# Contiguous weight blocks in DRAM: another layout for w_gv and for the spilled ternary w_out

## The chip, the cores and the metric

The kernel runs on one Trainium2 chip, on 8 cores at once. Each core handles one sequence of the batch and reads the same weights; the cores don't exchange data. Time is device time in microseconds of the slowest core. Engines: TensorE (PE, with its weight loads PEld), VectorE (DVE), ScalarE (ACT), GpSimd (POOL) and SyncE (SP). Each core has 16 DMA engines. In this kernel SP, ACT and POOL issue DMAs, each on its own queue.

## What is computed

A complex linear recurrence (256 states, 2048 steps, width 2048) with a residual and a layer norm, then a gated feed-forward layer with quantized activations and ternary weights, and another layer norm. What matters here is the feed-forward layer:

```python
def _weight_quant(w):
    s = jnp.clip(jnp.mean(jnp.abs(w)), 1e-05)
    q = jnp.clip(jnp.round(w / s), -1.0, 1.0) * s
def _L0_ffn_ref(x, norm_w, w_gv, w_out):      # w_gv 16384 x 2048, w_out 2048 x 8192
    h = _rmsnorm(x, norm_w)
    gv = _bitlinear(h, w_gv)                  # act_quant(h) @ weight_quant(w_gv).T
    value, gate = jnp.split(gv, 2, axis=-1)
    h = value * jax.nn.silu(gate)
    return residual + _bitlinear(h, w_out)
```

The scale of each weight matrix is the mean of its absolute values, so each matrix is read once in full for the scale and again to be quantized.

## The kernel before

All activations are kept transposed: features on the 128 partitions, time along the row. The program is one straight list per engine. Each DMA and instruction waits by semaphore for the last writer and the readers of the regions (2 KB granules) that it touches, and an engine handles its list strictly in the order in which the Python code emits it. A DMA's wait stands in the queue of the engine that issues it.

**Scales.** `emit_abs_chunk` (line 393) loads 1 MB in float32 through ACT's queue, alternately into WOF and WR, and ACT sums the absolute values. The 128 chunks of w_gv (`wgv_chunk`, line 385: 128 rows of 8 KB, 64 KB apart in DRAM) are spread over the recurrence and the first layer norm (0 to about 1400 us). The 64 chunks of w_out (128 rows of 8 KB, one contiguous megabyte) stand in pairs 0 to 15 of the first product, four in each.

**First product** (lines 760 to 880, about 1411 to 4010 us). It goes over 64 pairs p; each pair has 128 value features and 128 gate features. `wload(p, side, sl)` (line 722) brings 2048 x 128 float32 weights, 1 MB, into one of four slots of P2 through SP's queue: each partition takes 16 pieces of 512 bytes. `wquant` (line 729) turns a slot into ternary bf16 with two Sign activations on ACT (lines 732 and 736) and an addition on DVE (line 740). While pair p multiplies, wload and wquant prepare p + 1; a slot is free again when its two signs are done. A pair has two halves of time, th 0 in psA and th 1 in psB, with 64 matmuls each. After each half DVE scales value and gate (lines 797 and 802), ACT does silu (line 807), DVE multiplies (line 810), and POOL's queue writes the result to h2sp (line 835). ACT's order within a pair is: silu of th 0, four signs for pair p + 1, silu of th 1, and then what the pair carries besides: four abs chunks of w_out (pairs 0 to 15), nothing (16 and 49 to 63), or two calls of `emit_wout_prep` (17 to 48). One such call (line 744) loads 128 rows of w_out (1 MB) into WOF through ACT's queue, makes two signs of it (lines 747 and 750), adds them on DVE (line 754) into WOQ (half of P3), and writes WOQ to the DRAM tensor wq2sp through POOL's queue (line 758). WOF and WOQ are single buffers.

**Second product** (`d_mm`, line 964, about 4010 us to the end). It goes over four quarters q of 512 time steps, each with two halves seg of the 8192 hidden features. d_mm has 8 groups dg of 256 output features, and a group has 4 blocks of 16 matmuls. Each block loads its weights from wq2sp into one of two slots of WR through POOL's queue (line 976): 128 partitions x 8 rows of 512 bytes. A slot is free when its block's matmuls have ended. `d_chain` (line 938) loads one tile of h2sp through SP's queue and quantizes it in six DVE instructions; 32 of them prepare a seg and are emitted among the groups of the d_mm before. With seg 1 each group is followed by an epilogue: DVE and POOL add up and scale (lines 1019 to 1029) beside loads of x1sp and writes of z2sp on ACT's queue, and PE forms the sums for the layer norm (lines 1041 and 1054). When a quarter is complete, `d_rowsL` and 16 times `d_apply_a` (line 1085, two POOL instructions and a write on POOL's queue) are emitted behind the 32 chains of the next d_mm with seg 0.

## Time and profile before

| | us |
|---|---|
| plain runs, median of 2 (6303.96 and 6308.45) | 6306.21 |
| the profiled execution, slowest core | 6224.15 |
| its span (core 1) | 6222.6 |
| spans of its cores | 5947.3 to 6222.6 |
| mean granted TensorE clock by core | 0.796 to 0.809 of full speed |

| stage on core 1 | from, us | to, us |
|---|---|---|
| recurrence, first layer norm, scale of w_gv | 0 | 1411 |
| first product, pairs 0 to 16 | 1411 | about 2180 |
| pairs 17 to 48 | about 2180 | about 3600 |
| pairs 49 to 63 | about 3600 | 4010 |
| second product and last layer norm | 4010 | 6223 |

The profile is one execution on the chip, read on its slowest core. In the chain of work each row is a start, a duration and what the time went to; for a DMA, the tensors name its target and source. "P" stands for the tensors P1, P2 and P3 together, since numbers are left out. An idle time in square brackets in a timeline stands before the instruction, with what ended it.

### The profile page before, as it was taken

What the parts mean: (1) busy time and instruction counts of PE and PEld (TensorE: products, weight loads), DVE (VectorE), ACT (ScalarE), POOL (GpSimd) and SP (SyncE); (2) the same over time, 40 slices, a digit from 0 to 9 for tenths busy, and PEclk for the clock granted to TensorE, in tenths of its full rate; (3) what the DMA queues carried; (4) which work ended last, traced back from release to release, by engine and by line L of the source; (5) the groups of instructions that cost most, each with busy time, mean ns of one, the idle gap of its engine ahead of it and who ended that gap; (6) DMA issues with size and microseconds to landing.
All of it is one profiled execution on the core that took longest, in us unless ns stands there. A gap on an engine that the chain in (4) does not pass through costs nothing.

```text
span 6222.6 us, 43701 instructions; the slowest of 8 cores (5947.3 to 6222.6 us)
## 1 busy us (share of the span) xinstructions
PE 3503.7 (56%) x13489; PEld 1343.4 (22%) x13489; DVE 2563.9 (41%) x3497; ACT 1403.9 (23%) x1134; POOL 712.2 (11%) x805
## 2 busy tenths in 40 slices
PE   1224232107667676767676789737773674476274
PEld 0100000003222232323232334312221221122121
DVE  1333665472222233333323244486573466157100
ACT  2222212223433334343434333200000000000000
POOL 0110000000000000000000000001112221311314
PEclk9757666558888888888888899869886887788586
DMA  8232534555555444444444434124442443344333
GB/s 221 85 107 86 164 123 164 172 180 161 156 158 155 133 131 125 136 130 137 129 126 130 137 91 98 40 65 119 127 125 84 122 124 91 112 123 114 92 104 103
DMA packets 457454, 774.78 MB, mean 125 GB/s; under 512 B 24412, under 2 KB 323583, under 8 KB 423943
## 3 DMA queue, kind: packets, MB, share of 16 engines
q10 hardware_dynamic: 64512, 318.80, 15.0%
q1 hardware_dynamic: 323880, 209.87, 14.5%
q0 software_dynamic: 68832, 243.32, 13.0%
q8 instruction: 110, 1.80, 0.1%
q14 instruction: 120, 0.98, 0.1%
HBM read 662.83 MB, written 117.44 MB: 125 GB/s over the span
## 4 chain that ended last, share of the span: by engine, by line
DMA 38%; PE 21%; DVE 15%; ACT 11%; issue 9%; POOL 5%; DVEq 1%; ACTq 0%; POOLq 0%; SPq 0%
DMA WOF<-woutT 13%; PE psA L987 6%; DMA WR<-wgvT 5%; DMA WOF<-wgvT 5%; PE psA L785 4%; DMA WR<-wq2sp 4%; PE psB L785 4%; ACT HBF L736 3%; DMA CBF<-h2sp 3%; DMA wq2sp<-P 3%; DMA WR<-woutT 3%; ACT P L747 2%; ACT WR L750 2%; DMA CBF<-x1sp 2%; DVE HBF L797 2%
## 5 line engine op out<-in xcount | busy, mean ns | idle before, releaser
L987 PE MATMUL psA<-P,WR 128*128 128x512 bf16 x3072 | 766.1, 410 | 505.7 <-DMA WR<-wq2sp 400.5
L785 PE MATMUL psA<-P,CBF 128*128 128x512 bf16 x2048 | 510.2, 410 | 333.5 <-DVE CBF L740 323.9
L785 PE MATMUL psA<-P,MNA 128*128 128x512 bf16 x2048 | 506.9, 408 | 297.0 <-DVE MNA L740 287.4
L987 PEld LDWEIGHTS psA<-P,WR 128*128 128x128 bf16 x3072 | 309.0, 103 | 995.8 <-issue 710.7
L785 PE MATMUL psB<-P,MNA 128*128 128x512 bf16 x2048 | 457.4, 379 | 9.6
L785 PE MATMUL psB<-P,CBF 128*128 128x512 bf16 x2048 | 457.4, 379 | 9.6
L754 DVE TENSOR_TENSOR P<-P,WR 128x2048 bf16<-128x2048 bf16 x64 | 78.4, 1225 | 815.0 <-ACT WR L750 815.0
L785 PEld LDWEIGHTS psA<-P,CBF 128*128 128x128 bf16 x2048 | 210.9, 104 | 631.4 <-issue 440.2
L976 POOL DMA_DIRECT2D WR<-wq2sp x256 | 228.0, 891 | 1018.2 <-PE psA L987 731.6
L785 PEld LDWEIGHTS psA<-P,MNA 128*128 128x128 bf16 x2048 | 209.8, 103 | 592.5 <-issue 399.2
L400 ACT ACTIVATE WOF<-WOF 128x2048 f32<-128x2048 f32 x96 | 183.5, 1911 | 511.0 <-DMA WOF<-woutT 267.2
L810 DVE TENSOR_TENSOR CBF<-CBF,HBF 128x1024 bf16<-128x1024 f32 x128 | 156.8, 1225 | 338.3 <-ACT HBF L807 338.3
L747 ACT ACTIVATE P<-WOF,colS 128x2048 bf16<-128x2048 f32 x64 | 128.2, 2003 | 691.7 <-DMA WOF<-woutT 453.5
L987 PE MATMUL psB<-P,WR 128*128 128x512 bf16 x1024 | 246.1, 399 | 56.9 <-DMA WR<-wq2sp 56.3
L1049 ACT ACTIVATE P<-Z2S 128x512 f32<-128x512 f32 x64 | 40.4, 631 | 1016.4 <-DVE Z2S L1019 567.4
L400 ACT ACTIVATE WR<-WR 128x2048 f32<-128x2048 f32 x96 | 183.4, 1911 | 357.8 <-DMA WR<-wgvT 251.2
L835 POOL DMA_DIRECT2D h2sp<-CBF x128 | 69.5, 543 | 1670.2 <-DVE CBF L810 1497.8
L785 PEld LDWEIGHTS psB<-P,MNA 128*128 128x128 bf16 x2048 | 197.8, 98 | 264.1 <-issue 39.3
L785 PEld LDWEIGHTS psB<-P,CBF 128*128 128x128 bf16 x2048 | 197.6, 97 | 264.3 <-issue 39.3
L736 ACT ACTIVATE HBF<-P,colS 128x2048 bf16<-128x2048 f32 x128 | 254.4, 1987 | 0.0
L807 ACT ACTIVATE HBF<-HBF 128x1024 f32<-128x1024 f32 x128 | 135.2, 1056 | 514.7 <-DVE HBF L797 514.7
L1019 DVE TENSOR_TENSOR Z2S<-psA,P 128x512 f32<-128x512 f32 x48 | 33.0, 687 | 423.9 <-PE psA L987 423.9
(217 smaller groups left out, 4125.4 us busy)
## 6 DMA issues: line engine op xcount, KB each, us to landing
P<-wgvT SPq DMA_DIRECT2D x128, 1024.0 KB
WR<-wq2sp POOLq DMA_DIRECT2D x256, 512.0 KB, 5.2
WOF<-woutT ACTq DMA_DIRECT2D x96, 1024.0 KB, 9.5
WOF<-wgvT ACTq DMA_DIRECT2D x64, 1024.0 KB, 4.9
WR<-wgvT ACTq DMA_DIRECT2D x64, 1024.0 KB, 4.8
h2sp<-CBF POOLq DMA_DIRECT2D x128, 256.0 KB, 4.1
WR<-woutT ACTq DMA_DIRECT2D x32, 1024.0 KB, 4.9
wq2sp<-P POOLq DMA_DIRECT2D x64, 512.0 KB, 3.3
```

What stands on the lines that cost most here:

```text
L400: b.op("scalar", lambda s, slot=slot, buf=buf: s.activation(buf, buf, AF.Abs, accum_out=slots[:, slot:slot + 1]), reads=breg, writes=breg ...
L736: b.op("scalar", lambda s, sl=sl, SGa=SGa: s.activation(SGa, WV[:, sl * 2048:(sl + 1) * 2048], AF.Sign, bias=colS[:, 0:1]), reads=R("P2", ...
L747: b.op("scalar", lambda s: s.activation(WOQ[:, 0:2048], WOF[:], AF.Sign, bias=colS2[:, 1:2]), reads=R("WOF", 0, 2048) + [("colS2", 0)], wr ...
L750: b.op("scalar", lambda s: s.activation(WR[:, 2048:4096], WOF[:], AF.Sign, bias=colS2[:, 0:1]), reads=R("WOF", 0, 2048) + [("colS2", 0)], ...
L754: b.op("vector", lambda v: v.tensor_tensor(WOQ[:, 0:2048], WOQ[:, 0:2048], WR[:, 2048:4096], OP.add), reads=R("P3", 2048, 3072) + R("WR", ...
L785: sv=sv, last=last: t.matmul(PS[:, (vg * 2 + tq) * 512:(vg * 2 + tq + 1) * 512], WQap(sv + vg)[:, a * 128:(a + 1) * 128], P1[:, a * T + th ...
L797: b.op("vector", lambda v, PS=PS, th=th: v.tensor_tensor(GS[:, 0:1024], PS[:, 1024:2048], dqa1rep[:, th * 1024:(th + 1) * 1024], OP.mult), ...
L807: b.op("scalar", lambda s: s.activation(SIL[:, 0:1024], GS[:, 0:1024], AF.Silu), reads=R("HBF2", 0, 2048, es=2), writes=R("HBF2", 2048, 40 ...
L810: b.op("vector", lambda v, hsl=hsl: v.tensor_tensor(H2T[:, hsl * 1024:(hsl + 1) * 1024], T2[:, 0:1024], SIL[:, 0:1024], OP.mult), reads=R( ...
L835: b.dma("gpsimd", lambda g, p=p, th=th, hsl=hsl: g.dma_start(out=h2sp_t[:, p, th * 1024:(th + 1) * 1024], in_=H2T[:, hsl * 1024:(hsl + 1) ...
L976: b.dma("gpsimd", lambda g, d0=d0, gj=gj, sl=sl: g.dma_start(out=WR[:, sl * 2048:(sl + 1) * 2048].rearrange("p (j c) -> p j c", j=8), in_= ...
L987: seg=seg, PSm=PSm: t.matmul(PSm(ds), WR[:, sl * 2048 + jj * 256 + ds * 128: sl * 2048 + jj * 256 + (ds + 1) * 128], P1[:, seg * 16384 + j ...
```

## The change

Two tensors in DRAM get another order, and the three DMAs that touch them another access pattern. The host hands over w_gv as 128 blocks, one for each wload, in which a partition's 16 x 128 values lie side by side; a block is one contiguous megabyte. The abs chunks of w_gv read the same blocks. wq2sp is ordered by output group dg, then by block of 8 row tiles, then by partition, so that a WR load of d_mm reads a contiguous 512 KB with 4 KB for each partition. In turn, the write of emit_wout_prep, so far 128 rows of 4 KB, spreads each partition's row over the 8 groups, 512 bytes each, with 4 MiB from group to group. No instruction is added or taken away, and no queue, buffer, wait or order changes.

```diff
-    wgvT_h = nc.dram_tensor("wgvT", [D, 2 * OH], F32, kind="ExternalInput").ap()
+    wgvL_h = nc.dram_tensor("wgvL", [128, 128, DT, 128], F32,
+                            kind="ExternalInput").ap()
...
-    wq2sp = nc.dram_tensor("wq2sp", [OH, D], BF16, kind=ik).ap()
+    wq2sp = nc.dram_tensor("wq2sp", [8, 8, 128, 8, 256], BF16, kind=ik).ap()
...
     def wgv_chunk(ci):
-        return wgv4[ci // 8][:, ci % 8, :]
+        return wgvL_h[ci].rearrange("p a o -> p (a o)")
...
     def wload(p, side, sl):
-        ocol = p * 128 + (0 if side == 0 else OH)
-        b.dma("sync", lambda s, ocol=ocol, sl=sl: s.dma_start(
+        blk = side * 64 + p
+        b.dma("sync", lambda s, blk=blk, sl=sl: s.dma_start(
             out=WV[:, sl * 2048:(sl + 1) * 2048].rearrange("p (a o) -> p a o", a=DT),
-            in_=wgvT_t[:, :, ocol:ocol + 128]),
+            in_=wgvL_h[blk]),
             writes=R("P2", sl * 2048, (sl + 1) * 2048))
...
         b.dma("gpsimd", lambda g, j=j: g.dma_start(
-            out=wq2_t[:, j, 0:2048], in_=WOQ[:, 0:2048]),
+            out=wq2sp[:, j // 8, :, j % 8, :].rearrange("g p c -> p g c"),
+            in_=WOQ[:, 0:2048].rearrange("p (g c) -> p g c", g=8)),
             reads=R("P3", 2048, 3072), writes=[("wq2sp", j)])
...
-                b.dma("gpsimd", lambda g, d0=d0, gj=gj, sl=sl: g.dma_start(
+                b.dma("gpsimd", lambda g, dg=dg, gj=gj, sl=sl: g.dma_start(
                     out=WR[:, sl * 2048:(sl + 1) * 2048].rearrange(
                         "p (j c) -> p j c", j=8),
-                    in_=wq2_t[:, gj:gj + 8, d0 * 128:(d0 + 2) * 128]),
+                    in_=wq2sp[dg, gj // 8]),
...
-    wgvT = np.ascontiguousarray(np.asarray(L0_ffn_w_gv).T)
+    wgvT = np.asarray(L0_ffn_w_gv).T
+    wgvL = np.ascontiguousarray(
+        wgvT.reshape(DT, 128, 128, 128).transpose(2, 1, 0, 3))
```

## Rows read from the trace of the kernel before

**Rows 1.** Windows: stretch, length, PE, PEld, DVE, ACT, POOL, clock, DMA share, GB/s.

```profile
2190.00:3600.00 1410.00, 970.72 (x4074) 408.53 (x4071) 462.56 (x448) 559.33 (x320) 69.17 (x128) 0.85 0.45 130
4010.00:6223.00 2213.00, 1238.81 (x4395) 436.86 (x4395) 1057.87 (x1729) 78.95 (x133) 507.35 (x513) 0.78 0.37 107
```

**Rows 2.** Chain that ended last (start, duration, what), pairs 17 to 48 and later.

```profile
2622.30 14.96 DMA WOF<-woutT
...
2643.22 5.03 DMA wq2sp<-P
...
3651.05 6.71 PE psA L785 x31
...
3679.91 6.70 PE psA L785 x31
```

**Rows 3.** The same chain in one of the pairs 0 to 15.

```profile
1659.21 14.86 DMA WOF<-woutT
...
1674.20 4.82 DMA WR<-woutT
```

**Rows 4.** Timeline of SP's queue: start and extent of six wloads, the first ahead.

```profile
2615.96 93.13 SPq L724 DMA_DIRECT2D P<-wgvT  x6
```

**Rows 5.** Groups of instructions: out<-in xcount | busy, mean ns | idle before.

```profile
L736 ACT ACTIVATE HBF<-P,colS 128x2048 bf16<-128x2048 f32 x128 | 254.4, 1987 | 0.0
...
L976 POOL DMA_DIRECT2D WR<-wq2sp x256 | 228.0, 891 | 1018.2 <-PE psA L987 731.6 <-PE psB L987 193.6 <-DMA WR<-wq2sp 80.9
...
L758 POOL DMA_DIRECT2D wq2sp<-P x64 | 34.4, 537 | 903.2 <-DVE P L754 883.7 <-issue 19.5
```

**Rows 6.** Windows: two wloads with the WOF load; one woutT chunk alone.

```profile
2618.00:2630.00 12.00, 11.85 (x46) 4.86 (x45) 6.01 (x6) 2.73 (x2) 0.55 (x1) 0.83 0.77 164
...
1676.00:1678.00 2.00, 2.00 (x10) 0.76 (x8) 0.00 (x0) 0.16 (x2) 0.00 (x0) 1.00 0.94 393
```

**Rows 7.** DMA queues, SP's: packets, MB, share of 16 engines' span.

```profile
q1 hardware_dynamic: 323880, 209.87, 14.5%
```

**Rows 8.** DMA issues: count, KB each, median us from issue to landing.

```profile
WR<-wq2sp POOLq DMA_DIRECT2D x256, 512.0 KB, 5.2
...
WR<-wgvT ACTq DMA_DIRECT2D x64, 1024.0 KB, 4.8
...
wq2sp<-P POOLq DMA_DIRECT2D x64, 512.0 KB, 3.3
```

**Rows 9.** Timeline of PE: the last block before d_rowsL, in quarter 1, seg 0.

```profile
4674.60 3.61 PE L987 MATMUL psB<-P,WR 128*128 128x512 bf16 x16 [0.52 <-DMA WR<-wq2sp]
```

**Rows 10.** Timeline of PE: second half of a group of seg 1.

```profile
4911.91 8.75 PE L987 MATMUL psB<-P,WR 128*128 128x512 bf16 x32 [2.35 <-DMA WR<-wq2sp]
```

**Rows 11.** Who waited for whom, whole span: us in total, times, longest.

```profile
ACT P L747 <- DMA WOF<-woutT: 453.5, 32, 16.7
...
ACT WOF L400 <- DMA WOF<-woutT: 267.2, 32, 14.8
...
ACT P L747 <- DMA wq2sp<-P: 238.2, 32, 9.0
...
DVE Z2S L1029 <- DMA CBF<-x1sp: 132.1, 32, 6.0
```

**Rows 12.** Timeline of PE: d_quant before dg 0; d_rowsL; a group behind d_apply_a.

```profile
4089.89 1.86 PE L987 MATMUL psA<-P,WR 128*128 128x512 bf16 x4 [6.23 <-DVE P L257]
...
4709.87 2.04 PE L226 MATMUL psB<-MXA,c_ones 1*128 1x512 f32 x2 [31.66 <-DVE rows L1069]
...
4792.65 8.84 PE L987 MATMUL psA<-P,WR 128*128 128x512 bf16 x32 [32.21 <-DMA WR<-wq2sp]
```

**Rows 13.** DVE's waits in seg 0 of quarter 0 (4163 to 4300) and 1 (4557 to 4720).

```profile
DVE MNA L949 <- DMA CBF<-h2sp: 14.7, 11, 2.5
...
DVE MNA L949 <- DMA CBF<-h2sp: 7.1, 7, 1.3
```

**Rows 14.** Chain that ended last on core 4, pairs 17 to 48.

```profile
2600.96 10.07 DMA WOF<-woutT
```

## What the change does to the time: the prediction

> **What bounds the kernel now.** I read the page first: no engine is busy for more than 56% of the span, so no engine's own work is the limit. I then cut the execution into stages (busy time by windows). Two rows of them matter [rows 1]. In the middle of the first matrix product (2190 to 3600 us) PE is busy for 971 of 1410 us, in the second product (4010 to 6223) for 1239 of 2213.
>
> The chain of work that ended last tells why the middle is slow [rows 2, 3]. Pairs 17 to 48 (32 pairs) each contain two calls of emit_wout_prep on ACT. The first call's load of WOF takes 14.96 us from issue to landing, and ACT, which handles everything in program order, stands still for it. The 1410 us of the stage are these 32 pairs, 44.1 us each [rows 1]. Pairs 0 to 15 have four abs chunks each: the first takes 14.86 us, the one after it 4.82 us, though both are 1 MB of contiguous woutT [rows 3]. The late pairs, without this load, run 3679.91 - 3651.05 = 28.9 us apart at the full clock [rows 2]: that is PE's floor.
>
> Why is the first load three times slower? It follows two wload transfers, which SP issues as soon as ACT has read the slot: the first 6.3 us before the WOF load (2615.96 against 2622.30, [rows 2, 4]), the second when ACT is through two more signs of 1.99 us [rows 5], which overlap by 0.1, so 3.8 us later. In the stretch that follows the 16 DMA engines are busy 77% of the time and move only 164 GB/s (2618 to 2630), while a lone contiguous chunk moves 393 GB/s at a busy share of 0.94 [rows 6]. SP's queue shows what they consist of: 323,880 packets for 209.87 MB [rows 7], and the 128 wloads alone, at 128 partitions x 16 rows of 512 bytes, account for 262,144 of them. So the loads occupy the engines with pieces, not with bytes.
>
> In the second product the list of issues gives 5.2 us from issue to landing for each 512 KB WR load [rows 8]; there are two slots, and the 16 matmuls of a block take 3.61 us [rows 9]. PE stalls for 2.35 us in the middle of each output group [rows 10].
>
> **The change, part by part.** The sum is made against the profiled execution, 6224 us (span 6222.6). The two plain runs shown are at 6306, 82 us above it.
>
> *wload, read side.* Same 1 MB, same queue, same slot and same waits. A partition's 8 KB becomes contiguous on both sides. I take it that the two adjoining dimensions are joined, so that 2048 pieces become 128, as for the woutT chunks, which have 8 KB rows. Two loads of 1 MB at 393 GB/s need 5.3 us of the engines. The first is issued 6.3 us and the second 2.5 us before the WOF load, so only the tail of the second meets it. The lone chunk's landing is 4.8 us [rows 3, 8]; I add 0.9 for that tail and the h2sp write and take 5.7. Silu covers about 0.9 us of it, so ACT's idle time becomes 4.8.
> Now: 453.5 us over 32 pairs, and for pairs 0 to 15 the 267.2 us of WOF chunks less 16 later ones at about 3 (4.82 less the 1.9 in which ACT works on the chunk before), which is 219 [rows 3, 11]. Together 672.5; afterwards 48 x 4.8 = 230; **-442 us**. The ends: landing 4.9 (no meeting to speak of) gives -480; 7.3, half as long again as the lone one, gives -365. With 9.2 us less, the periods are about 34.5 us in pairs 0 to 15 and, with the write below, 37.4 in pairs 17 to 48, still above the 28.9 of PE, so the gain isn't cut by PE. ACT's next silu needs PE's group th 0: that takes half of 28.9 us and has begun before the WOF load is issued, while ACT asks for it some 23 us after (5.7 landing, two signs, the write, two signs), so no new wait stands there. The late pairs are bound by PE and gain nothing.
> The Trainium skill (DMA: Bandwidth & Descriptors, Latency and other measured facts) has copies between HBM tensors slowed from 207 to 103 GB/s where the row pitch is a large power of two from 4 MiB on. The old wload steps 64 KB from partition to partition and 8 MiB from row to row within one, and its 164 GB/s lies between; the page's remedy, tiles laid out contiguously, is this edit. By its 207 GB/s the two loads would need 10 us and the gain would be smaller; this trace has 393 GB/s for contiguous rows, and the measurement decides.
>
> *Abs chunks of w_gv.* 8 KB rows 64 KB apart become contiguous ones. WR<-wgvT lands in 4.8 us with the first kind of row [rows 8], the lone woutT chunk in 4.82 with the second [rows 3]. **0**, give or take 0.1 us x 128 = 13.
>
> *wq2sp, write side.* The 64 writes (POOL queue) turn from 4 KB rows into 1024 pieces of 512 bytes. The first write of each pair is waited for: the second call's sign needs WOQ. It takes 5.03 us in the chain and 238.2 us of ACT's idle time over 32 [rows 2, 11]. The second write has 15 us and more until it is needed and stays hidden. The trace has no write in 512-byte pieces; the nearest row is the same 512 KB in the same pieces the other way, 5.2 against 3.3 us [rows 8]. That is +1.9, its share of the meeting with the second WOF load 0.6: +2.5 x 32 = **+80 us**. The ends: +0.35 (only POOL's issue, 0.54 to 0.89 us, [rows 5]) gives +11; a doubled write, +5.25, gives +168. Behind it POOL's queue holds only the h2sp write of the next half, which has slack.
>
> *WR load, read side.* 1024 pieces of 512 bytes become 128 rows of 4 KB; POOL's issue should fall from 0.89 to 0.54 us. Landing falls from 5.2 to about 3.5: the 3.3 of the same-sized write with 4 KB rows is nearest [rows 8]. The slot comes free as a block ends, and the next block lasts 3.6 us, so the stall in the group all but ends. Where does that count?
> - d_mm with seg 1, 32 groups, about 30 us each: PE's matmuls and the epilogue are in series, with the four DVE chains of 4.05 us (1.86 + 6.23 us for two, [rows 12]) beside the matmuls. 16.2 us of DVE fit in 14.4 to 16 us of matmuls plus the 3.6 before them. So 2.35 x 32 = **-75** (-45 if a landing of 4.4 leaves 0.95 of it). The epilogue's second x1sp load competes with two WR loads: its wait is 132.1/32 = 4.1 us [rows 11], I take 1 off: **-32** (0 to -64).
> - d_mm with seg 0 is bound by DVE: PE stops at about 4678 and waits 31.7 us until d_rowsL comes after the 32 chains [rows 9, 12]. Faster weights gain nothing there; only DVE's waits for h2sp loads count, 14.7 us in the first of the four segments and 7.1 in the next [rows 13], with 7.1 for the last two as well 36: **-29** (-10 to -36).
> - Nine groups wait for WR loads issued behind POOL's d_apply_a work (20 to 35 us, one of them 32.21, [rows 12]). Only landing and issue shrink, 3 us each: **-27** (0 to -40).
>
> Sum: -442 + 80 - 75 - 32 - 29 - 27 = **-525 us**, 6224 becomes 5699. The ends: -480 + 11 - 215 = -684, or 5540; -365 + 168 - 55 = -252, or 5972.
>
> To the runs: the cores of one execution already differ, 5947 to 6223 us, and the faster core 4 differs in just this wait: its WOF loads take 10.07 us in place of 14.96 [rows 14]. If the 82 us of the runs are more of it, they go with it; if they are spread over everything, they stay. I take half: **5740 us**.
>
> **Rivals.**
> 1. *The load is short but others hold it up.* The wloads get faster on paper, yet landing only falls to core 4's 10.07 us, since the neighbour's traffic or the memory sets it. Then the first term is 48 x 4.9 = -235 and the time 6224 - 318 = 5906 to 5988. For it: that spread between cores. Against it: the lone chunk's 4.8 us with all eight cores at work.
> 2. *It doesn't do what it says.* The 3-dimensional patterns keep 512-byte pieces; wload and WR loads stay as slow, and only the written-back pieces are new: 6306 + 80 = 6386, at best about 6250 if contiguous addresses help a little. For it: the diff flattens the abs chunk by hand, and wload not. Against: nothing in the trace; I know of no row with joinable dimensions.
> 3. *Slower, through the write-back.* The 512-byte writes scatter over 8 groups 4 MiB apart. With the reads' gain of 605 us and 2% of 6306 (126 us), each of the 32 writes on the path must cost 731/32 = 22.8 us more than now. The same pieces read take 5.2 us, so this needs five times that. At 10 us more than now, so 7.5 beyond my term, it would end at 5740 + 240 = 5980. The page named above would have 512 KB take 5.1 us at 103 GB/s, if its 4 MiB pitch counts here, some 40 us more than my term; no trace so far shows such a write.
> 4. *More than forecast:* PE's clock, 0.78 in the last stage, rises as stalls go; 8.75 against 2 x 3.61 us for 32 matmuls [rows 9, 10] is 1.5 us in each of up to 64 half groups, another 100 us, so 5640.
>
> **How the numbers follow.** Forecast and the larger gain together 0.73, rival 1 0.16, rival 2 0.08, rival 3 at its full price 0.03 (a dearer write that leaves a gain is within the forecast's range). A measurement of this kernel tells about 2% from no change. Faster by over 2% (under 6180): 0.73 + 0.16 and a little of rival 2, 0.90. Same: most of rival 2, 0.07. Slower: 0.03. The ends of the sum with 0 to 82 us for the runs are 5540 to 6054; 8 in 10 is 5560 to 5980, which takes in most of rival 1.
>
> **What would show it.** SP's queue falls from 323,880 packets to 78,120 (128 packets a wload); if it doesn't, rival 2 holds. The first WOF load of a pair lands in 5 to 7 us, pairs are 34 to 38 us apart and the clock of that stage rises. The wq2sp write lands in 5 to 6 us, with POOL's issue near 0.89. The WR load lands in under 4 us, and the 2.35 us stalls go; groups of seg 1 take about 27 us, while seg 0 and the waits behind d_apply_a hardly move. I am wrong first if the landing of WOF stays at 10 us, and next if the write goes over 10.

## The result, and the profile after

| | before | after |
|---|---|---|
| median, us | 6257.94 (10 runs, 6222.36 to 6314.14) | 5869.26 (12 runs, 5855.33 to 5975.44) |
| ratio after : before, 95% interval | | 0.9411 [0.9381, 0.9441] |
| the profiled execution | 6224.15 | 5866.08 |
| spans of its cores | 5947.3 to 6222.6 | 5835.0 to 5864.3 |

The change is faster by 5.9%. Medians in this document are over all runs of a kernel; ratios and the profiles leave out executions in which one half of the chip ran at a lower clock. The forecast was 5740 us with a range of 5560 to 5980. The time lies inside it, 129 us above the forecast. The sum for the profiled execution was -525 us; it became -358. Below, the missing 167 us are found first, and then the cause of the gain, which was not the one that the prediction gave.

The page's list of queues and of DMA issues of after (packets, MB, share of 16 engines; count, KB each, median us to landing):

```profile
q1 hardware_dynamic: 78120, 209.87, 12.7%
...
WR<-wq2sp POOLq DMA_DIRECT2D x256, 512.0 KB, 3.7
WOF<-woutT ACTq DMA_DIRECT2D x96, 1024.0 KB, 6.6
...
WR<-wgvL ACTq DMA_DIRECT2D x64, 1024.0 KB, 4.9
...
wq2sp<-P POOLq DMA_DIRECT2D x64, 512.0 KB, 7.6
```

SP's packets fell to exactly the number forecast, against the 323,880 of [rows 7]: the pieces were joined. The WR loads land in 3.7 us, the wq2sp writes in 7.6 where 3.3 stood [rows 8].

Windows of after: the first stage, pairs 0 to 16, pairs 17 to 48, and the second product (columns as in [rows 1]):

```profile
0.00:1421.00 1421.00, 343.06 (x892) 89.16 (x893) 652.18 (x924) 333.06 (x363) 100.94 (x100) 0.69 0.46 145
1421.00:2067.00 646.00, 546.06 (x2317) 231.65 (x2318) 215.88 (x220) 303.58 (x239) 18.94 (x35) 0.92 0.53 180
2067.00:3372.00 1305.00, 982.27 (x4113) 413.40 (x4111) 464.98 (x451) 560.17 (x321) 93.22 (x128) 0.88 0.56 141
3780.00:5864.00 2084.00, 1189.83 (x4399) 424.52 (x4399) 1053.60 (x1733) 78.93 (x133) 416.96 (x513) 0.78 0.36 113
```

Against the table of stages before, the first stage is 10 us longer (1411 to 1421). Pairs 0 to 16 take 646 us for about 769 (-123), pairs 17 to 48 take 1305 for about 1420 (-115), the late pairs 408 for 410 (-2), and the second product 2084 for 2213 (-129). (The stretch of [rows 1] starts 10 us into pair 17; the first WOF load of that pair is issued at 2179.6 us before and at 2066.8 after.) Together that is -359, but for a microsecond the difference of the two profiles. The prediction's terms give -142 for pairs 0 to 16, -220 for pairs 17 to 48 and -163 for the second product: the middle stage, from which most was expected, gave the smallest part of it, about half.

Who waited for whom in after, whole span (us in total, times, longest), answering [rows 11]:

```profile
ACT P L745 <- DMA wq2sp<-P: 316.6, 32, 13.4
PE psA L986 <- DMA WR<-wq2sp: 302.4, 84, 31.8
ACT P L745 <- DMA WOF<-woutT: 260.8, 32, 12.8
...
ACT WOF L398 <- DMA WOF<-woutT: 142.6, 32, 6.6
...
DVE Z2S L1028 <- DMA CBF<-x1sp: 150.1, 32, 7.7
```

In pairs 17 to 48 ACT's wait for the WOF load fell from 453.5 to 260.8 us (-193), and its wait for the write rose from 238.2 to 316.6 (+78). The net of -114 is nearly the stage's -115. In pairs 0 to 15 the wait fell from 267.2 to 142.6 (-125), nearly the -123 of that stage. So the two stages answer differently to the same edit of the load. The chain of after shows it, first in pairs 17 to 48 and then in pairs 0 to 15 (start, duration, what):

```profile
2599.41 7.53 DMA wq2sp<-P
...
2624.73 11.68 DMA WOF<-woutT
...
2642.38 6.85 DMA wq2sp<-P
```

```profile
1629.99 6.70 DMA WOF<-woutT
1636.82 6.08 DMA WR<-woutT
...
1666.27 6.80 DMA WOF<-woutT
```

Where no wq2sp is written, the first WOF load takes 6.7 us. Where it is written, the same load takes 11.68 here. That is one of the longest: over the 32 pairs it takes from 4.8 to 13.7 us, 9.1 at the median, against 7.0 at the median of pairs 0 to 15. Before, both medians were near 15 us (14.9 and 14.6). The timeline around that load tells what lies in between (start and extent us, engine, line, what):

```profile
2612.86 0.90 POOL L756 DMA_DIRECT2D wq2sp<-P  x1 [12.55 <-DVE P L752]
2616.59 0.56 POOL L834 DMA_DIRECT2D h2sp<-CBF  x1 [2.83 <-DVE CBF L809]
2618.39 4.11 SPq L722 DMA_DIRECT2D P<-wgvL  x2
2624.73 0.34 ACTq L743 DMA_DIRECT2D WOF<-woutT  x1
```

The pair's second write, issued at 2612.86, is followed at 2618.39 and 4 us later by the two wloads, and by the WOF load at 2624.73. In the ten microseconds of the wloads the DMA engines are 88% busy and move 162 GB/s, no better than the 164 GB/s of [rows 6], although no wload has small pieces any more (windows, after):

```profile
2618.00:2628.00 10.00, 8.21 (x26) 3.18 (x27) 6.67 (x7) 5.17 (x4) 0.22 (x1) 0.64 0.88 162
```

This is a correlation so far. The experiments take the two halves of the change apart and then ask what makes a transfer slow.

### The profile page after: what moved, and what is told of

Its sections match the earlier page's. It is cut to its first block, busy times and chain, and to the rows that moved or that the text cites. A ratio compares the mean times of both kernels' runs of the same rounds, so it can differ in the third digit from the quotient of the medians.

```text
span 5864.3 us, 43701 instructions; the slowest of 8 cores (5835.0 to 5864.3 us)
## 1 busy us (share of the span) xinstructions
PE 3452.5 (59%) x13489; PEld 1330.4 (23%) x13489; DVE 2558.5 (44%) x3497; ACT 1403.8 (24%) x1134; POOL 645.7 (11%) x805
## 3 DMA queue, kind: packets, MB, share of 16 engines
q0 software_dynamic: 68832, 243.32, 14.6%
q1 hardware_dynamic: 78120, 209.87, 12.7%
## 4 chain that ended last, share of the span: by engine, by line
DMA 32%; PE 24%; DVE 17%; ACT 11%; issue 10%; POOL 5%; DVEq 1%; ACTq 0%; POOLq 0%; SPq 0%
DMA WOF<-woutT 7%; PE psA L986 6%; PE psA L784 6%; DMA WR<-wgvL 5%; PE psB L784 5%; DMA WOF<-wgvL 5%; DMA wq2sp<-P 4%; DMA WR<-wq2sp 3%; ACT HBF L734 3%; DMA WR<-woutT 2%; DMA CBF<-x1sp 2%; ACT P L745 2%; ACT WR L748 2%; DVE HBF L796 2%; PE psB L986 2%
## 5 line engine op out<-in xcount | busy, mean ns | idle before, releaser
L986 PE MATMUL psA<-P,WR 128*128 128x512 bf16 x3072 | 725.3, 394 | 408.4 <-DMA WR<-wq2sp 302.4
L745 ACT ACTIVATE P<-WOF,colS 128x2048 bf16<-128x2048 f32 x64 | 128.2, 2003 | 577.4 <-DMA wq2sp<-P 316.6
L734 ACT ACTIVATE HBF<-P,colS 128x2048 bf16<-128x2048 f32 x128 | 254.3, 1987 | 0.0
L975 POOL DMA_DIRECT2D WR<-wq2sp x256 | 137.3, 537 | 1028.4 <-PE psA L986 768.5
L986 PE MATMUL psB<-P,WR 128*128 128x512 bf16 x1024 | 233.4, 384 | 26.1 <-DMA WR<-wq2sp 25.6
L225 PE MATMUL psA<-REP,c_ones 1*128 1x512 f32 x16 | 15.4, 1059 | 343.6 <-DVE REP L582 199.4
```

What stands on the lines that cost most here:

```text
L734: b.op("scalar", lambda s, sl=sl, SGa=SGa: s.activation(SGa, WV[:, sl * 2048:(sl + 1) * 2048], AF.Sign, bias=colS[:, 0:1]), reads=R("P2", ...
L745: b.op("scalar", lambda s: s.activation(WOQ[:, 0:2048], WOF[:], AF.Sign, bias=colS2[:, 1:2]), reads=R("WOF", 0, 2048) + [("colS2", 0)], wr ...
L975: b.dma("gpsimd", lambda g, dg=dg, gj=gj, sl=sl: g.dma_start(out=WR[:, sl * 2048:(sl + 1) * 2048].rearrange("p (j c) -> p j c", j=8), in_= ...
L986: seg=seg, PSm=PSm: t.matmul(PSm(ds), WR[:, sl * 2048 + jj * 256 + ds * 128: sl * 2048 + jj * 256 + (ds + 1) * 128], P1[:, seg * 16384 + j ...
```

## Experiments

Experiments that ran together share their runs of the kernel before. Its median was 6248.44 us beside w1 to w4, 6211.08 (6049.11 to 6281.6) beside w9, w7, w5 and w6, 6231.91 (6068.87 to 6329.44) beside w10 and w11, and 6242.04 (6153.62 to 6288.18) beside w12 and w13. There is no ratio with an interval for w6, w10 and w11; for them only medians are compared.

### One half of the change at a time

**w1_wgv_only** has the new w_gv blocks and the old wq2sp. Its diff is shown against after.

```diff
-    wq2sp = nc.dram_tensor("wq2sp", [8, 8, 128, 8, 256], BF16, kind=ik).ap()
+    wq2sp = nc.dram_tensor("wq2sp", [OH, D], BF16, kind=ik).ap()
+    wq2_t = wq2sp.rearrange("(j p) d -> p j d", p=128)
...
+            out=wq2_t[:, j, 0:2048], in_=WOQ[:, 0:2048]),
...
+                    in_=wq2_t[:, gj:gj + 8, d0 * 128:(d0 + 2) * 128]),
```

> The layout of w_gv from the changed kernel, wq2sp as before (writes of 128 rows of 4 KB, WR loads in 512-byte pieces). Theory A (the written 512-byte pieces hold the DMA engines, and the second write of a pair collides with the next pair's loads): ACT's idle time for the WOF loads of pairs 17 to 48 falls from the changed kernel's 8.15 us to the 5.9 that pairs 0 to 15 have, and the wait for the write from 9.9 to 7.4 us a pair: the first product is 150 us shorter than in the changed kernel, the second 130 longer, together 5850. Theory B (the contiguous loads collide among themselves, the write costs only its own wait): WOF idle stays at 8.1, 80 us shorter and 130 longer, 5920.

Measured: 5864.28 us (5850.2 to 5929.93), ratio 0.9404 [0.9326, 0.9482]. Half of the change gives all of its gain. Its waits:

```profile
ACT P L746 <- DMA wq2sp<-P: 242.2, 32, 10.3
ACT P L746 <- DMA WOF<-woutT: 179.3, 32, 6.8
...
ACT WOF L399 <- DMA WOF<-woutT: 142.6, 32, 5.7
```

In pairs 17 to 48 the WOF load is now waited for 5.6 us each time, near the 4.8 of the prediction, and not 8.15 as in after. It lands in 6.6 us at the median.

**w2_wq2_only** is the converse: the old w_gv, the new wq2sp. The diff is that of the change without the lines on w_gv.

> wq2sp in the new layout alone, w_gv as before. The second product as in the changed kernel, 130 us shorter than before. Theory A: the writes' pieces meet wload's pieces, pairs 17 to 48 are dearer by 5 us each (2.4 for the wait, the rest for the collision), 160 in all: 6290, no gain over before (6258). Theory B: only the wait, 80 us: 6210.

Measured: 6305.8 us (6305.11 to 6317.09), ratio 1.0125 [1.0043, 1.0208]. Alone, the new wq2sp makes the kernel slower, by 1.3% with an interval of 0.4 to 2.1%. Its waits beside those of [rows 11]: the WOF load +66, the write +105, the WOF loads of pairs 0 to 15 +15, together 186 us. Less the 129 us that the second product gained in after, 57 are left, as by the medians (6306 - 6248). So beside the old loads the scattered write costs some 186 us, more than the 133 priced below for it beside the new ones.

```profile
ACT P L746 <- DMA WOF<-woutT: 520.0, 32, 21.2
ACT P L746 <- DMA wq2sp<-P: 343.4, 32, 14.1
...
ACT WOF L399 <- DMA WOF<-woutT: 281.9, 32, 18.2
```

### The read side without the write side

**w3_contig_write** is after with one difference: the write puts its 128 rows of 4 KB at one place, as before. The values land where the WR loads don't expect them, so the second product computes with reordered weights; shapes, bytes and the number of instructions are those of after. The WR loads wait for all writes.

```diff
-            out=wq2sp[:, j // 8, :, j % 8, :].rearrange("g p c -> p g c"),
-            in_=WOQ[:, 0:2048].rearrange("p (g c) -> p g c", g=8)),
+            out=wq2sp[j // 8, j % 8].rearrange("p a c -> p (a c)"),
+            in_=WOQ[:, 0:2048]),
```

> The changed kernel, but each write of emit_wout_prep goes to 512 KB in a row, 4 KB for each partition, so that wq2sp holds the weights in another order than the loads of the second product take them for (the output is not the reference's). Loads are all contiguous, writes too. Theory A: 150 us under the changed kernel, 5720, with ACT idle 5.9 us for WOF in pairs 17 to 48. Theory B: 80 us under it, 5790, WOF idle 8.1 us.

Measured: 5735.82 us (5731.9 to 5756.63), ratio 0.9212 [0.9148, 0.9275].

```profile
ACT P L745 <- DMA wq2sp<-P: 248.2, 32, 9.6
ACT P L745 <- DMA WOF<-woutT: 178.9, 32, 6.7
```

Now the three parts can be priced. w1 against before: -384 us for the new w_gv blocks. w3 against w1: -128 for contiguous WR loads. After against w3: +133 for the scattered write. The last two cancel.

**w4_first_scatter** scatters only the first write of each pair, into a dump tensor, and writes the second in 4 KB rows. It leaves out half of the ternary w_out: the second product reads the 32 tiles that are kept, twice. Its diff is shown against after.

```diff
+        if j % 2 == 0:
+            b.dma("gpsimd", lambda g, j=j: g.dma_start(
+                out=wqdump[:, j // 8, :, j % 8, :].rearrange("g p c -> p g c"),
...
+        else:
+            b.dma("gpsimd", lambda g, j=j: g.dma_start(
+                out=wq2sp[j // 2].rearrange("p a c -> p (a c)"),
```

> The changed kernel with the first write of each pair scattered in 512-byte pieces, as there, and the second written in 4 KB rows; the second product reads only the second half of the weights, each block twice (the output is not the reference's). Theory A: the wait for the first write stays at 9.9 us, WOF idle falls to 5.9: 70 us under the changed kernel, 5800. Theory B: nothing falls, 5870.

Measured: 5844.23 us (5841.88 to 5935.6), ratio 0.9377 [0.9301, 0.9452]. ACT waits 341.1 us for the scattered first write and 183.3 for the WOF load. So the first write costs 93 us more than in w3 (341.1 - 248.2), about the +80 of the prediction. With the second write scattered as well (after), the wait for the WOF load goes up from 183.3 to 260.8, +78, and the first write's falls to 316.6, -24. The second write, which nobody waits for, does cost, through the load behind it: 53 us by the waits, 25 by the medians (5869 - 5844). The two scales agree on the sign, and the median of w4 lies below every run of after (lowest 5855.33). The size is only known to a few tens of microseconds: the interval of w4's ratio reaches about 47 us to each side, that of after about 19.

### What makes a transfer slow: pieces, or where they lie

The prediction said that pieces occupy the engines. The change alters two things at once: the number of pieces and their distance in DRAM. The distance is what the rule of the Trainium skill speaks of that the prediction weighed and set aside.

**w9_pieces_near** is the kernel before with w_gv ordered so that a load still takes 16 pieces of 512 bytes for each partition, but 128 KB apart and not 8 MiB, and from partition to partition 1 KB and not 64.

```diff
-    wgvT_h = nc.dram_tensor("wgvT", [D, 2 * OH], F32, kind="ExternalInput").ap()
+    wgvL_h = nc.dram_tensor("wgvL", [64, DT, 128, 2, 128], F32,
+                            kind="ExternalInput").ap()
...
-            in_=wgvT_t[:, :, ocol:ocol + 128]),
+            in_=wgvL_h[p, :, :, side, :].rearrange("a p o -> p a o")),
```

> wq2sp as before. w_gv lies in blocks of 2 MB, one for each pair, and a wload reads 16 pieces of 512 bytes for each partition as before, but the pieces of a partition are 128 KB apart in place of 8 MiB, and those of neighbouring partitions 1 KB in place of 64 KB. It is to be held against the kernel with the layout of w_gv alone (5864) and the kernel before (6248). Theory P (the number of pieces costs the time): nothing is gained, the first WOF load of a pair lands in 14 to 15 us, 6240. Theory Q (the far pitch, a large power of two, costs it, as the Trainium skill, DMA: Bandwidth & Descriptors, Latency and other measured facts, has it for row pitches of 4 MiB and more): it lands in 6 to 7 us, 5870.

Measured: 5873.28 us (5862.97 to 5898.49), ratio 0.965 [0.9524, 0.9775]; the runs of the kernel before beside it are widely scattered (6049 to 6282), so its own time says more. By its median it stands 9 us from w1 (5864.28), which has one piece for each partition. Its queue, its waits, and a row of its chain:

```profile
q1 hardware_dynamic: 323880, 209.87, 13.4%
```

```profile
ACT P L747 <- DMA WOF<-woutT: 201.0, 32, 8.4
ACT WOF L401 <- DMA WOF<-woutT: 167.2, 32, 8.3
```

```profile
2632.74 6.14 DMA WOF<-woutT
```

The packets are those of before, all 323,880, and the load that took 14.96 us lands in 6.14 in the row shown and in 7.0 at the median of the 32 pairs, where w1 has 6.6. In pairs 0 to 15 its median is 8.5 us for w1's 6.3. The number of pieces costs 22 us of waits in pairs 17 to 48 (201.0 against 179.3) and 25 in pairs 0 to 15; their place in DRAM costs the rest.

**w7_pitch512k** asks the same of the write. It is after with the eight groups of a partition 512 KB apart and not 4 MiB; the write still has 1024 pieces of 512 bytes, and the WR load is still one contiguous 512 KB.

```diff
-            out=wq2sp[:, j // 8, :, j % 8, :].rearrange("g p c -> p g c"),
+            out=wq2sp[j // 8, :, :, j % 8, :].rearrange("g p c -> p g c"),
...
-                    in_=wq2sp[dg, gj // 8]),
+                    in_=wq2sp[gj // 8, dg]),
```

> The changed kernel with the two outer dimensions of wq2sp exchanged: the 8 groups that a write scatters to are 512 KB apart in place of 4 MiB. The write still has 1024 pieces of 512 bytes, the WR loads are the same contiguous 512 KB. Theory P (pieces): the write lands in 7.6 us as in the changed kernel, 5870. Theory Q (pitch): it lands in about 3.5 us and the pairs 17 to 48 lose the 150 us that the scattered write costs, 5720.

Measured: 5733.96 us (5725.83 to 5799.29), ratio 0.941 [0.9257, 0.9564]; by its median the same as w3 (5735.82), whose write has no small pieces at all.

```profile
wq2sp<-P POOLq DMA_DIRECT2D x64, 512.0 KB, 4.3
```

```profile
ACT P L745 <- DMA wq2sp<-P: 230.5, 32, 9.6
ACT P L745 <- DMA WOF<-woutT: 178.1, 32, 7.2
```

The write lands in 4.3 us for 7.6 (w3's, without small pieces, in 3.4), and both waits are back at w3's. An exchange of two indices takes the 133 us away. No run pads the 4 MiB of a write, so for writes only the nearer distance is shown to help.

### Which distance, and is it the distance as such

Three more orders of w_gv, with wq2sp and all else as before.

**w11_padded_rows** makes each row of w_gv longer by 1024 unused columns: partitions 68 KiB apart, pieces 8.5 MiB.

```diff
-    wgvT_h = nc.dram_tensor("wgvT", [D, 2 * OH], F32, kind="ExternalInput").ap()
+    wgvT_h = nc.dram_tensor("wgvT", [D, 2 * OH + 1024], F32,
+                            kind="ExternalInput").ap()
```

> The kernel before, with one edit: each row of the first weight matrix gets 1024 unused columns at its end, so that rows lie 68 KiB apart and not 64, and the sixteen 512-byte pieces of a partition 8.5 MiB apart and not 8. Every transfer has the shape, the pieces and the descriptors of the kernel before. Theory Q (the power-of-two spacing of the pieces makes the load dear): the 453 us that ScalarE waits for the second product's weights in pairs 17 to 48 fall to about 200, the time to about 5870, the same as with all pieces made one. Theory P (the number of pieces or the distance as such is dear, whatever its bits): nothing changes, 6200 to 6300. If only part of the distance matters, a time between the two says how much of the gain is the power of two.

**w12_pad_blocks** pads only behind each 128 rows: partitions 64 KiB apart as before, pieces 8 MiB + 64 KiB.

```diff
-    wgvT_h = nc.dram_tensor("wgvT", [D, 2 * OH], F32, kind="ExternalInput").ap()
+    wgvT_h = nc.dram_tensor("wgvT", [DT, 129 * 2 * OH], F32,
+                            kind="ExternalInput").ap()
...
-    wgvT_t = wgvT_h.rearrange("(a p) o -> p a o", p=128)
+    wgvT_t = wgvT_h[:, 0:256 * OH].rearrange("a (p o) -> p a o", p=128)
```

> The kernel before, with padding behind each 128 rows of the first weight matrix only: the partitions of a load still lie 64 KB apart, but the sixteen 512-byte pieces of a partition lie 8 MiB + 64 KB apart in place of 8 MiB. It is half of the padding of every row (5935 us). If the spacing of the sixteen pieces is what costs, it ends where that run did, at 5900 to 5970, with ScalarE's waits for the second product's weights in pairs 17 to 48 near 254 us. If the 64 KB between partitions is what costs, nothing is gained: 6200 to 6300 and about 450 us. Between the two, both count.

**w13_near_partitions** leaves the pieces exactly 8 MiB apart and puts the partitions side by side, 512 bytes apart.

```diff
-    wgvT_h = nc.dram_tensor("wgvT", [D, 2 * OH], F32, kind="ExternalInput").ap()
+    wgvT_h = nc.dram_tensor("wgvT", [DT, 128, 128, 128], F32,
+                            kind="ExternalInput").ap()
...
-            in_=wgvT_t[:, :, ocol:ocol + 128]),
+            in_=wgvT_h[:, ocol].rearrange("a p o -> p a o")),
```

> The converse: the first weight matrix ordered so that the partitions of a load lie 512 bytes apart (128 of them make a contiguous 64 KB), while the sixteen pieces of a partition stay 8 MiB apart. If the spacing of the sixteen pieces costs by itself, it stays at 6200 to 6300 us with waits near 450 us. If the 64 KB between partitions costs, or if the two have to come together, it falls to about 5870 to 5940 with waits near 200 to 250 us.

Measured, with w9, w1 and before for comparison. The waits are ACT's for the WOF loads in pairs 17 to 48 and for the woutT chunks in WOF in pairs 0 to 15. Landing is the median, over the 32 pairs 17 to 48, of the time that the first WOF load of a pair takes, on the slowest core of the profiled execution and on the core on which it is shortest.

| kernel | pieces apart | partitions apart | packets of SP's queue | median, us | waits, us | landing, us |
|---|---|---|---|---|---|---|
| before | 8 MiB | 64 KiB | 323,880 | 6258 | 453.5; 267.2 | 14.9; 9.8 |
| w13 | 8 MiB | 512 B | 127,272 | 6253 (6241 to 6344) | 464.3; 289.7 | 15.7; 9.3 |
| w12 | 8 MiB + 64 KiB | 64 KiB | 323,880 | 6057 (6015 to 6108) | 348.6; 231.9 | 11.6; 7.8 |
| w11 | 8.5 MiB | 68 KiB | 323,880 | 5935 (5915 to 6013) | 254.3; 218.1 | 8.2; 7.0 |
| w9 | 128 KiB | 1 KiB | 323,880 | 5873 (5863 to 5898) | 201.0; 167.2 | 7.0; 6.4 |
| w1 | one piece | 8 KiB | 78,120 | 5864 (5850 to 5930) | 179.3; 142.6 | 6.6; 6.4 |

One such load each from the chains of w13, w12 and w11, in this order:

```profile
2627.85 15.72 DMA WOF<-woutT
```

```profile
2596.07 11.27 DMA WOF<-woutT
```

```profile
2411.41 10.93 DMA WOF<-woutT
```

And the queue of w13:

```profile
q1 hardware_dynamic: 127272, 209.87, 16.4%
```

w13 is the strongest row. Its loads need 512 packets each (127,272 less the 78,120 - 16,384 = 61,736 of the queue's other transfers, over 128 loads) where before needs 2048 [rows 7], the queue still takes 16.4% of the engines' span, and nothing is gained: ratio 1.0067 [1.0021, 1.0114]. Fewer packets at 8 MiB are no faster. (Each partition still receives 16 pieces of 512 bytes; what is fewer is the packets that the profile counts.) w11 has all the packets, at a greater distance than before, and by its median gains 297 of the 368 us that w1 gains over the same kernel before (6231.91). So it isn't distance as such either: exactly 8 MiB is dear, and a step off it is much cheaper. w12's smaller step gives 185 us (ratio 0.9708 [0.9592, 0.9823], so 1.8 to 4.1%); of the 399 us of waits that w1 takes away it takes 140. Between w12 and w11 both distances change, so whether the rest of w11's gain comes from the larger step between pieces or from the odd one between partitions stays open. w11's row of 10.93 us is of its early pairs: in the first 14 of the 32 the load takes 7.7 to 11.7 us, mostly near 11, and in the other 18 it takes 6.1 to 8.7. Nothing tested says why it changes.

The addresses within a transfer aren't the whole of it, since cores that do the same work at the same addresses differ within one execution. In pairs 17 to 48 of w12 the load lands in 7.8 to 8.1 us at the median on cores 0, 1, 6 and 7, and in 11.6 to 12.5 on cores 2 to 5; two rows of its list of cores:

```profile
core 1: 5941.8 us, clock 0.803
core 3: 6077.9 us, clock 0.794
```

Before has 9.8 us on cores 4 and 5 and 14.9 to 15.2 on the others. Neighbouring cores (0 and 1, 2 and 3, and so on) go together in both. In w1 all eight have 6.4 to 7.3 us and in w9 6.4 to 7.0, so with the near orders the two levels are gone. What the cores do to each other, all reading the same weights, was not tested: a run on fewer cores would tell. The order of the layouts is the same on the slowest core and on the best one, as the table's last column shows.

### Taking the remaining waits out

**w5_two_woq** is after with WOQ doubled, so that the second call's sign no longer waits for the first write.

```diff
+        k = j % 2
+        wq = WOQ[:, k * 2048:(k + 1) * 2048]
+        wr = R("P3", 2048 + k * 1024, 3072 + k * 1024)
```

> The changed kernel with two WOQ buffers, so that the second call's signs no longer wait for the first call's write. ACT's wait for the write (316.6 us) goes and the wait for the second WOF load takes its place, some 3 us of the 9.9 earlier: 80 us under the changed kernel, 5790. If the two writes of a pair, then closer together, hold up the loads of the next pair by more, it stays at 5870.

Measured: 5770.4 us (5728.61 to 5777.99), ratio 0.946 [0.9326, 0.9595]. The write's wait vanishes and another takes its place: the WOF load is waited for in both calls, 64 times, while the write behind it lands in 8.7 us.

```profile
ACT P L748 <- DMA WOF<-woutT: 434.8, 64, 9.9
```

Of 317 us, the median shows 99 gained (5869 - 5770), near the 80 expected.

**w6_prefetch** adds to it that each load of w_out, and each abs chunk, is issued two calls ahead, into WOF and Z2S in turn.

```diff
+        wf, wfr = WF2[k], WF2R[k]
...
+        if j + 2 < PAIRS:
+            wout_load(j + 2)
```

> The changed kernel with two WOQ buffers and all of ACT's weight loads issued two ahead: each abs chunk's load as soon as its buffer was summed, and the w_out loads alternately into WOF and Z2S. The theory that ACT's waits in program order set the pairs 0 to 48: they fall from 40 us to PE's 29 to 31, 480 us, and the chunks of the first stage give 100 more: 5300. If the DMA engines are the limit where the loads come closer together, the pairs stay at 35 us or more: 5600.

Measured: 5441.33 us (5393.41 to 5504.54), between the two times expected. The scattered write is back, and it lands in 27.2 us at the median, beside loads that are no longer spread out by ACT's waiting:

```profile
ACT P L766 <- DMA wq2sp<-P: 334.2, 53, 12.8
```

```profile
2573.58 30.35 DMA wq2sp<-P
2609.85 28.85 DMA wq2sp<-P
```

**w10_prefetch_512k** is w6 with the order of wq2sp from w7.

```diff
-            out=wq2sp[:, j // 8, :, j % 8, :].rearrange("g p c -> p g c"),
+            out=wq2sp[j // 8, :, :, j % 8, :].rearrange("g p c -> p g c"),
...
-                    in_=wq2sp[dg, gj // 8]),
+                    in_=wq2sp[gj // 8, dg]),
```

> The kernel with two staging buffers and loads issued two ahead, and in it the wq2sp layout whose eight groups of a partition lie 512 KB apart instead of 4 MiB. Theory Q (the spacing of the pieces costs, not their number): what was left in the chain of pairs 17 to 48 there was the write, landing in 27 us at the median; it falls to about 5 us, the 334 us of waits for it vanish, the pairs run at TensorE's pace of about 29 us, and the time falls by 100 to 150 us from 5441, to 5290 to 5340. Theory P (the 512-byte pieces themselves cost; the writes of that kernel waited for DMA engines that the early loads kept busy): the write has as many pieces as before, its landing stays over 15 us, and the time stays within 40 us of 5441.

Measured: 5266.52 us (5258.62 to 5502.43), beside 6231.91 for before: 0.845 of it by the medians. That is 175 us below w6 by the medians and 135 by the lowest runs. ACT waits for no write any more; the write lands in 7.6 us (about 5 was expected), and the loads of w_out into Z2S land in 8.1 us where w6 has 22.7. A window of w10 and its chain within it:

```profile
1921.00:2867.00 946.00, 926.44 (x4197) 407.12 (x4196) 470.47 (x452) 541.08 (x313) 88.82 (x124) 1.00 0.56 185
```

```profile
2401.36 7.08 PE psB L807 x32
...
2430.22 7.08 PE psB L807 x32
```

PE is busy for 926 of 946 us at the full clock, and one pair follows the other after 28.86 us, the floor that the prediction read in the late pairs. Of the versions tried it is the fastest, and in this stretch it can't get faster without less work for PE.

## Why the prediction was right in its number and wrong in its cause

That the time came out within 129 us is partly luck. The new order of w_gv takes away the small pieces and the 8 MiB between them at once, so the wrong cause gave the right remedy and nearly its price. The sum itself was 167 us too large, all but one of which can be placed. By the stages, pairs 0 to 48 gave 238 us where its terms have 362 (124 missing), the second product 129 where they have 163 (34 missing), and the first and the late stage came to +8 where they have 0. Of the 124, some 43 are the term of wload itself (442 against 399 in w1), and some 82 are the WOF load held up by the second write (260.8 against 179.3 in w1).

**wload, read side (-442).** The waits fell by 192.7 + 124.6 = 317 us. The term was too large, mostly for a reason that stands under the write side below: without the scattered write (w1) they fall by 274 + 125 = 399, 10% under the forecast, and the load is waited for 5.6 us where 4.8 was forecast. It lands in 6.6 us where 5.7 was forecast. So a load did get short, and rival 1 (10.07 us whatever is done) fell. In after its median is 9.1 us in pairs 17 to 48, near the rival's figure but for another reason. The pairs are 35.9 us apart in pairs 0 to 15 (34.5 forecast, 43.6 before) and 40.7 in pairs 17 to 48 (37.4 forecast, 44.3 before).

**The cause behind that term is the step that failed.** "So the loads occupy the engines with pieces, not with bytes" is wrong. w9 keeps every piece and lands in 7.0 us at the median; w13 has a quarter of the packets and takes 15.7. The packets of [rows 7] were taken for a cause because they were many, and no row of before could separate their number from their place. The rule that was weighed beside it points at what the runs found: the Trainium skill (DMA: Bandwidth & Descriptors, Latency and other measured facts) has pitches that are large powers of two, from 4 MiB on, halve a copy's speed. The runs agree: 8 MiB between the pieces of a load, and 4 MiB between those of a write, are dear; 128 KB, 512 KB and 8.5 MiB are cheaper or cheap. They differ from that rule in two points. It tells of the pitch from partition to partition in copies between HBM tensors. Here the pitch within a partition counts (w12), and bringing only the partitions together gains nothing (w13). And there a pad of 4 KiB on a pitch of 4 MiB brings back the full speed, while 64 KiB on the 8 MiB brought half of the gain here (w12, 185 us). Why such a step is dear no run shows. The prediction read the 393 GB/s of a contiguous chunk as evidence against that rule, while it only bears on the speed of the good layout. There the measurement did decide: with 6.6 us in w1 the landing is near the 5.7 that was worked out from the 393 GB/s.

**wq2sp, write side (+80).** The first write's wait rose by 78 us, as forecast. "The second write ... stays hidden" is the sentence that failed. Nobody waits for it, but it is still being written when the wloads and the WOF load arrive, and their wait is 261 us with it against 183 without (w4). By the medians the scattered writes cost 133 us in all, not 80. Rival 3 named the 4 MiB, with the second write left out of it; to make the kernel slower it needed 22.8 us for each write, and the wait for the first one rose by 2.5. Its reasoning by the 4 MiB was right, as w7 shows; the price worked out there from the Trainium skill, some 40 us above the term, was nearer to the 133 than the term, but by chance: it prices the first write, whose wait rose by the term's own size.

**WR loads, read side (-163 in four terms).** Landing fell from 5.2 to 3.7 us and POOL's issue from 0.89 to 0.54. The stage gave 129 us, w3 against w1 128, and PE's waits for WR loads fell by 129 in all, from 456.8 to 328.0. The groups of seg 1 show a stall that did not quite end (timeline of PE in after, to be read beside [rows 10]):

```profile
4105.74 7.48 PE L986 MATMUL psA<-P,WR 128*128 128x512 bf16 x32
4113.98 7.07 PE L986 MATMUL psA<-P,WR 128*128 128x512 bf16 x32 [0.76 <-DMA WR<-wq2sp]
```

2.35 us became 0.76: about 1.6 for each of 32 groups, 51 us and not 75. The eight groups of the first such segment take 221.9 us against 240.4, 2.3 each; over all four segments a group takes 28.0 us for 29.7, 1.7 less (27 us was forecast).

**x1sp (-32).** Wrong, in sign even: the wait rose from 132.1 to 150.1 us. It is 146.3 in w1, where the whole second product is the code of before. So it doesn't depend on the WR loads that it was said to compete with; it varies by this much between kernels, and nothing should have been taken off.

**h2sp waits (-29), groups behind d_apply_a (-27).** DVE's waits for h2sp fell from 79.8 to 25.0 us in all. Waits of about 30 us behind d_apply_a remain; the longest of PE's for a WR load is 31.8 us, for 34.6 before. That seg 0 is bound by DVE holds: in quarter 1 of after PE waits 47.30 us for d_rowsL, where 31.66 stood [rows 12].

**Abs chunks (0, give or take 13).** Right: WR<-wgvL lands in 4.9 us for 4.8; the first stage is 10 us longer.

**Rivals 2 and 4.** The packets rule out 2. For 4, the clock of the middle stage went from 0.85 to 0.88 and that of the last stayed at 0.78 [rows 1].

**The 82 us between profile and runs.** They were mostly the two runs shown: the median of ten runs before is 6258, 34 us above the profile and not 82. After stands at 5869 in the runs and 5866 in the profile, so nearly all of the offset went, where half was taken. The spans of its cores, 275 us apart before, are 29 apart. This spread differs from one execution to the next (47 to 329 us before, 21 to 135 after), and it isn't tied to the 8 MiB alone: w13 has cores from 5973 to 6248 us, but w2, with the same old order of w_gv, from 6269 to 6304, all of them slow. It comes where some cores are at the short landing and others at the long one.

## What to carry to other kernels

When a DMA moves few bytes for its busy share, look at the distances of its access pattern before its pieces: a step of 4 or 8 MiB cost more here than 2048 pieces did. The order of a tensor's indices removed it for the load and for the write; a pad removed part of it for the load. Price a write that nobody waits for by what runs beside it: it took DMA time from the load behind it. And test such a cause by keeping the packets and moving only the addresses, since a remedy that changes both will confirm either theory.

## What was not expected of the hardware

- 512-byte pieces at a near distance cost next to nothing: 2048 pieces against 128 for each megabyte made 9 us of 5870 by the medians and 46 of the two waits (w9, w1), and 1024 against 128 for each 512 KB write made nothing in the time, with a landing of 4.3 us for 3.4 (w7, w3).
- Exactly 8 MiB between pieces: the load behind two such wloads takes 15 to 16 us at the median of pairs 17 to 48 (w13, before), at 8 MiB + 64 KiB 11.6, at 8.5 MiB 8.2 (near 11 at first), at 128 KB 7.0. On the best core of each it is 9 to 10, 7.8, 7.0 and 6.4.
- Writes are dear at a far step too. 512 KB at 4 MiB land in 7.6 us, at 512 KB in 4.3. Beside loads issued ahead, the first kind lands in 27.2 us and the second in 7.6 (w6, w10).
- The cost isn't the same on all cores of one execution: before, the load lands in 9.8 us on two neighbouring cores and near 15 on the other six, and the spans are 275 us apart; after, 29.
- The issue on POOL does go by pieces: 0.54 us for a transfer with 128, 0.90 for one with 1024, near or far.
